# A gathered sum in the node pass of a graph network: one fp32 product, or a split by ACT and POOL and two fp32r products

**Trace summary.** How to read it: one execution, slowest core, us unless ns; L and a number is a source line. 1 busy time by engine, 2 the same in 40 slices (tenths; PEclk the granted TensorE clock), 3 DMA queues, 4 the chain that set the end, 5 groups by cost and what they waited for, 6 DMA issues and landing times.

```text
span 3997.2 us, 51640 instructions
## 1 busy us (share of the span) xinstructions
PE 3749.3 (94%) x17105; PEld 2858.9 (72%) x17105; DVE 2749.8 (69%) x5405; ACT 2033.7 (51%) x3278; POOL 1473.4 (37%) x1747
## 2 busy tenths in 40 slices
PE   6899977999999998899989889999999999999999
PEld 4677765777777774587578558877776776777777
DVE  7656544999999987744954687765556665665766
ACT  4666664565656556544844567752222223444332
POOL 3443102666666655201600442222225554443222
PEclk9999988999999999999999989999999999999999
DMA  3233322322232227323312337653335554322222
GB/s 113 72 106 110 103 73 85 93 84 93 83 93 83 93 71 231 130 98 106 85 74 98 101 101 219 220 172 98 96 96 159 163 162 125 99 95 90 99 98 92
DMA packets 253818, 445.87 MB, mean 112 GB/s; under 512 B 63170, under 2 KB 63426, under 8 KB 253554
## 3 DMA queue, kind: packets, MB, share of 16 engines
q1 hardware_dynamic: 195314, 339.36, 25.4%
q0 software_dynamic: 58240, 103.18, 9.7%
HBM read 287.71 MB, written 238.31 MB: 132 GB/s over the span
## 4 chain that ended last, share of the span: by engine, by line
PE 81%; DVE 7%; ACT 4%; issue 4%; DMA 2%; POOL 1%; POOLq 0%; DVEq 0%; ACTq 0%; SPq 0%
PE acc L614 18%; PE acc L616 18%; PE acc L615 18%; PE yps L1369 10%; PE tps L621 7%; PE acc L1311 2%; DVE st_all L1468 1%; DMA rr<-table,slot_src 1%; DVE kept L1377 1%; PE yps L621 1%; PE acc L621 1%; POOL rr L606 1%; ACT rows L752 1%; PE acc L791 1%; PE acc L793 1%
## 5 line engine op out<-in xcount | busy, mean ns | idle before, releaser
L614 PE MATMUL acc<-w_hi,kz_lo 128*128 128x512 f32 x2212 | 903.8, 409 | 29.4 <-DVE kz_lo L1387 27.4
L616 PE MATMUL acc<-w_hi,kz_hi 128*128 128x512 f32 x2212 | 869.0, 393 | 0.0
L615 PE MATMUL acc<-w_lo,kz_hi 128*128 128x512 f32 x2212 | 863.4, 390 | 0.0
L606 POOL DMA_INDIRECT rr<-table,slot_src x395 | 412.4, 1044 | 951.3 <-issue 561.3
L1392 ACT ACTIVATE kz_hi<-tps 128x512 fp32r<-128x512 f32 x395 | 235.9, 598 | 928.9 <-PE tps L621 928.8
L1369 PE MATMUL yps<-rr,sel 128*128 128x512 f32 x1106 | 590.9, 618 | 65.7 <-DMA rr<-table,slot_src 46.1
L1377 DVE SCALAR_TENSOR_TENSOR kept<-yps,dinv,kept 128x512 f32<-128x512 f32 x474 | 355.0, 749 | 404.7 <-PE yps L1369 404.5
L614 PEld LDWEIGHTS acc<-w_hi,kz_lo 128*128 128x128 f32 x2212 | 417.8, 189 | 103.7 <-issue 27.4
L616 PEld LDWEIGHTS acc<-w_hi,kz_hi 128*128 128x128 f32 x2212 | 416.6, 188 | 94.0
L615 PEld LDWEIGHTS acc<-w_lo,kz_hi 128*128 128x128 f32 x2212 | 419.0, 189 | 77.3 <-issue 0.2
L621 PEld LDWEIGHTS tps<-ident,kept 128*128 128x128 f32 x1580 | 197.7, 141 | 211.3 <-issue 137.9
(11 more groups left out here) (240 smaller groups left out, 8108.6 us busy)
## 6 DMA issues: line engine op xcount, KB each, us to landing
table<-tb SPq DMA_DIRECT2D x316, 256.0 KB, 3.4
table<-kept SPq DMA_DIRECT2D x158, 256.0 KB, 2.0
x_d<-y_buf SPq DMA_DIRECT2D x79, 256.0 KB, 3.4
table<-tb_buf SPq DMA_DIRECT2D x79, 256.0 KB, 3.6
kept<-table SPq DMA_DIRECT2D x79, 256.0 KB, 4.4
rr<-x_d SPq DMA_DIRECT2D x79, 256.0 KB, 2.9
x_d<-kept SPq DMA_DIRECT2D x79, 256.0 KB, 3.2
x_in<-x_d SPq DMA_DIRECT2D x79, 256.0 KB, 3.0
```

The source lines that it names most:

```text
L606: return pool.indirect_dma_start(dest, None, table[:, :], bass.IndirectOffsetOnAxis(ap=col, axis=0), bounds_check=table.shape[0] - 1, oob_ ...
L614: pe.matmul(y, lo[:, cs], wh[:, w_at + c, :], start=open_ and c == 0, stop=False)
L615: pe.matmul(y, hi[:, cs], wl[:, w_at + c, :], start=False, stop=False)
L616: last = pe.matmul(y, hi[:, cs], wh[:, w_at + c, :], start=False, stop=close and c == KC - 1)
```

**Starting point.**

| what | value |
|---|---|
| time, median of 3 runs | 4002.95 us (4002.68 to 4003.44) |
| profiled execution, its own time | 3998.84 us |
| its span in the profile | 3997.2 us |
| TensorE busy in the span | 3749.3 us (94%) |
| VectorE busy in the span | 2749.8 us (69%) |
| ACT busy in the span | 2033.7 us (51%) |
| POOL busy in the span | 1473.4 us (37%) |
| first and last gather product of the node pass | start at 654.9 and 1475.7 us |

**Computes.**

```python
agg = jax.ops.segment_sum(messages, dst, num_segments=x.shape[0])
u = mish(jnp.concatenate([x, agg], axis=-1) @ W3 + b3)
out = u @ W4 + b4
y = x + out
mu = jnp.mean(y, axis=-1, keepdims=True)
var = jnp.mean(jnp.square(y - mu), axis=-1, keepdims=True)
return (y - mu) * jax.lax.rsqrt(var + LN_EPS) * gamma + beta
```

**Change tried.** ACT copies each gathered tile to `mg_hi` in fp32r, POOL subtracts that from `mg` and writes the difference `mg_lo` in fp32r to the place of `mg` itself (both names stand for the same bytes). The selection matrix is written in fp32r, to the place of `nsel`. TensorE multiplies the selection with `mg_lo` and with `mg_hi`, two fp32r products, where it multiplied once in fp32. TensorE waits for POOL's subtraction instead of the gather's landing. ACT does its copy for the next tile ahead of that tile's normalisation, POOL its subtraction ahead of its two additions.

```diff
+        lap = ExitStack()
+        mg_lo = sb("mg_lo", [P, 3, D], F32R, lap)
+        lap.close()
         mg = sb("mg", [P, 3, D], F32, first)
+        mg_hi = sb("mg_hi", [P, 2, D], F32R, first)
+        lap = ExitStack()
+        nsel_r = sb("nsel_r", [P, 2, P], F32R, lap)
+        lap.close()
         nsel = sb("nsel", [P, 2, P], F32, first)
...
+        plan("N", "mrhi", NT)
+        plan("N", "mrlo", NT)
...
+        def node_rows_hi(act, t):
+            act.wait_ge(*at_dma("Nmg", t, 3))
+            if t >= 2:
+                act.wait_ge(*at("Nm3", t - 1))
+            nc.scalar.activation(mg_hi[:, t % 2, :], mg[:, t % 3, :], ACT.Copy).then_inc(S("Nmrhi"), 1)
+
+        def node_rows_lo(pool, t):
+            pool.wait_ge(*at("Nmrhi", t + 1))
+            pool.tensor_tensor(mg_lo[:, t % 3, :], mg[:, t % 3, :], mg_hi[:, t % 2, :].bitcast(F32), ALU.subtract)\
+                .then_inc(S("Nmrlo"), 1)
+
...
             node_gather(pool, 0)
             node_gather(pool, 1)
+            node_rows_lo(pool, 0)
             pool.wait_ge(*at("Nnrows", 64))
...
                     ln_shift(pool, "Npow_x1", t, ln_nb[:, 1, i:i + 1], ln_mv[:, 1, i, 0:1], ln_rs[:, 1, i:i + 1])
+                if b + 1 < NT:
+                    node_rows_lo(pool, b + 1)
                 if b < NT:
                     pool.wait_ge(*at("Nt1", b + 1))
                     pool.tensor_tensor(h_row(b), h_row(b), b4_row[:, :], ALU.add).then_inc(S("Nhb"), 1)
...
             landed(act, "Emput", ET, 2)
+            node_rows_hi(act, 0)
...
                 if b + 1 < NT:
+                    node_rows_hi(act, b + 1)
                     node_h(act, b + 1)
...
-            dve.tensor_scalar(nsel[:, t % 2, :], iota_row[:, :], slot_node[:, t:t + 1], None, ALU.is_equal)\
+            dve.tensor_scalar(nsel_r[:, t % 2, :], iota_row[:, :], slot_node[:, t:t + 1], None, ALU.is_equal)\
                 .then_inc(S("Nsel"), 1)
...
                     pe.wait_ge(*at("Nsel", b + 1))
-                    pe.wait_ge(*at_dma("Nmg", b, 3))
+                    pe.wait_ge(*at("Nmrlo", b + 1))
                     if b > 0:
                         pe.wait_ge(*at("Nnv", b))
-                    pe.matmul(acc[0][:, :], nsel[:, b % 2, :], mg[:, b % 3, :], start=True, stop=False)
+                    pe.matmul(acc[0][:, :], nsel_r[:, b % 2, :], mg_lo[:, b % 3, :], start=True, stop=False)
+                    pe.matmul(acc[0][:, :], nsel_r[:, b % 2, :], mg_hi[:, b % 2, :], start=False, stop=False)
```

**Forecast.** Before, TensorE bounds the steady node pass at 10.50 us a tile; after, VectorE at 9.56 + 1.3 + 0.26 = 11.1 us. 79 tiles make +48 us, the first tile about +2: 4052 us, range 3972 to 4062.

**Outcome.** New time over old: 0.9973, so close to no change.

| what | before | after |
|---|---|---|
| time, median of 13 runs each | 4003.06 us | 3992.72 us |
| ratio after / before (95% interval) | | 0.9973 (0.9964 to 0.9981) |
| span of the profiled execution | 3997.2 us | 3988.5 us |

The kernel became 10.3 us faster. The forecast was 4052 us, slower, with a range of 3972 to 4062 us: the time lies in the range, the direction was wrong.

What follows compares the result with a forecast made beforehand.

Steps and rivals of the forecast that it cites:

- the first tile: Node pass: the first tile now passes ACT and POOL before its product, about +2 us.
- TensorE's part: Gather product: two fp32r products take 0.46 us instead of 0.86, saving 0.40 us a tile, 32 us in 79 tiles.
- the length of the subtraction: POOL's added subtraction should last 1.30 us, like its other 128x512 tensor_tensor operations.
- the compare would wait for POOL's whole run: VectorE's selection compare gets no turn until POOL's unbroken run ends, so a third operation makes it end 1.3 us later.
- the +48 us: Node pass: VectorE at 11.1 us a tile, 0.6 us over the 10.50, in 79 tiles.
- the other side: Compare slips between POOL's operations or fp32r output needs no turn: VectorE within 10.1 us, about 3973 us; faster given 0.27.
- the two cases: Compare held for POOL's whole run, 4052 us (slower 0.66), or not held so, about 3973 us (faster 0.27).
- VectorE becomes the bound: Node pass: VectorE, not TensorE, sets the pace at 11.1 us a tile, 0.6 us over the 10.50.
- the prediction's own sum: VectorE's time a tile: 9.56 busy + 1.3 compare delay + 0.26 = 11.1 us.

**Why the direction was wrong.**

**What decided the time.** The kernel became 10.3 us faster, where 49 us slower were forecast. The split saves TensorE 0.39 us a tile, and the added POOL subtraction takes back most of it through VectorE: it pushes POOL's `beta` addition onto VectorE's product that makes `u`, which takes 1.14 instead of 0.68 us. VectorE then needs 10.36 us a tile (10.09 busy, 0.27 between operations) and sets the pace, against 10.52 before, when TensorE set it, and the 10.1 that TensorE now needs. 79 tiles times 0.16 us, less about 2 us for the first tile, make 10.6 us; 10.3 were measured. Three further kernels bear this out, beside 4004 us for the kernel before in the same series. Without the subtraction (both products then take the high part, so the low part is missing from the sum) the kernel took 3972 us. With the `beta` addition moved out of the way and the subtraction kept it took 3979 us, and with copy and subtraction but the fp32 product 4008 us.

**Right: what bounds the pass, and TensorE's part.** TensorE was the bound at 10.50 us a tile, and two fp32r products take 0.47 us where the fp32 product took 0.86. The 32 us that this was said to give are what the kernel without the subtraction gained (4004.2 to 3972.1); 30 of them show in the tiles of the pass.

**Right: ACT, the length of the subtraction, the first tile.** Forecast were a copy of about 0.6 us that fits into ACT's idle time, a subtraction of 1.30 us and a first tile about 2 us later. The copy to the high part took 0.63 us beside ACT's other work, the subtraction 1.30 us, and the first gather product began 2.1 us later, measured from the first normalised tile (7.36 us behind it before, 9.48 after).

**Wrong, and the step that decided the forecast: the compare would wait for POOL's whole run.** The prediction read from one row that VectorE's compare, which builds the selection matrix and was issued while one POOL addition ran and ended behind the next, "gets no turn until POOL's unbroken run is over", and put 1.3 us a tile on a run that is one operation longer. The row showed a run whose last operation was also the next one, so it could not tell "until the run is over" from "until the next operation is over". Another tile of the same trace, the fourth, could have told (kernel before: start, us, engine, line, operation):

```profile
683.35 1.29 POOL L1145 TENSOR_TENSOR rows<-rows,b_row 128x512 f32<-128x512 f32 x1
...
684.00 0.73 DVE L1219 TENSOR_SCALAR nsel<-iota_row,slot_node 128x128 f32<-128x128 f32 x1
...
684.60 1.27 POOL L1147 TENSOR_TENSOR rows<-rows,beta_row 128x512 f32<-128x512 f32 x1
```

There the compare came in the middle of the first addition and ended at 684.73, 0.09 us behind that one, though the second followed without a gap. After the change it ended behind the second of three, in 1.39 us, unchanged; and with the old fp32 output and the run of three, again in 1.39 us. So this term was 0, not +1.3 us a tile, and with it the +48 us fell. What stands in its place is the 0.46 us that `u`'s product lost.

**Wrong: the other side was priced as if nothing else met POOL.** The prediction said that if the compare slips in between POOL's operations, VectorE stays within 10.1 us and the kernel takes 3973 us. The compare's wait did not grow, and VectorE took 10.36 us all the same. Missing was the next VectorE operation in the shadow of the longer run: `u`'s product starts 0.6 us before it ends. The Trainium skill's page "SBUF — State Buffer", section "Who interferes with whom", has this case: "A DVE instruction with two SBUF inputs contends with a GpSimd instruction that reads SBUF" (DVE is VectorE, GpSimd is POOL). The traces agree: `u`'s product and the update of `y` that reads two SBUF tiles were held to 1.14 and 1.67 us beside a POOL operation, while the sum that reads one operand from PSUM kept its 0.67 us.

That the measured time lies inside the stated range (3972 to 4062 us) is no merit of the mechanism: the range spans the two cases, and neither came as described.

**Right in kind: VectorE becomes the bound.** Before the change it had 0.94 us a tile of idle time, of which 0.68 was the wait for ACT's high part of the activated rows (`zu_hi`), and that wait was the first to go, as said. With the measured 0.46 us in place of the 1.3, the prediction's own sum gives 9.56 + 0.46 + 0.26 = 10.28 us a tile, close to the 10.36 that came. With such a delay this idle time nearly covers the cost where TensorE stays slow (copy and subtraction alone: +4 us), and covers only part of it where TensorE gets 0.4 us faster.

**Not a rule for moving work on POOL.** Put earlier in POOL's order, ahead of a small power computation, the same subtraction left `u`'s product at 0.68 us, but held the update of `y` to 1.67 us in every other tile, and the kernel took 4007 us: the whole gain was gone. The place in POOL's order decides which VectorE operation it meets. How much of this loss comes from the held update is not shown, for the loop also fell into two alternating orders, in which VectorE was busy for no more than 182.77 of 200 us.

**What to carry to other kernels.**

Before work is put on POOL, lay its timeline beside VectorE's: list every VectorE operation in the shadow of the longer run, see which of them read two operands from SBUF (or, like the compare, have stretched beside POOL before), and price each for the POOL operation it meets, not for the run. When the bound engine is made faster, take the idle time of the second engine first: here VectorE had 0.26 us a tile beyond a wait that shrinks by itself, so a delay of half a microsecond decided how much of 32 us was left. Where one POOL operation hits a long VectorE operation, moving a different POOL operation with loose deadlines (the `beta` addition) can be the cheaper cure.

**What the runs showed of the hardware.**

VectorE's compare (0.25 us alone) met POOL's 128x512 operations in 453 tiles of the six profiled executions, and in each of them it ended 0.07 to 0.10 us behind the end of one of these operations. Which one, its arrival decided. In 403 tiles it came 0.00 to 0.03 us ahead of the next operation, ended behind that one and took 1.37 to 1.41 us. In the other 50 it came earlier, by at least 0.26 us, and ended behind the operation in progress, also where the next one followed without a gap. In the kernel with the early subtraction both are seen in two tiles in a row: 0.02 us ahead of the next addition it took 1.39 us, 0.27 us ahead 0.40 us. So a quarter of a microsecond in the arrival of the same instruction costs 1 us, and how many POOL operations follow makes no difference. No arrival between 0.03 and 0.26 us ahead occurs in these runs, so where the border lies was not measured.
